# Two pairs of the first maxima beside the last feed-forward items, a lead of eight, an earlier first turn, and late low halves on GpSimd

**Profile.** How to read it: one execution, slowest core, us unless ns; L and a number is a source line. 1 busy time by engine, 2 the same in 40 slices (tenths; PEclk the granted TensorE clock), 3 DMA queues, 4 the chain that set the end, 5 groups by cost and what they waited for, 6 DMA issues and landing times.

```text
span 541.8 us, 16206 instructions
## 1 busy us (share of the span) xinstructions
PE 517.6 (96%) x6826; PEld 271.5 (50%) x6826; DVE 434.8 (80%) x783; ACT 365.6 (67%) x700; POOL 399.9 (74%) x197
## 2 busy tenths in 40 slices
PE   8889987889999999999999999999999999999997
PEld 8656642343454554454455445445545545333665
DVE  5567688999888888888888788888887882999753
ACT  4466634528777767877777677777777777977453
POOL 4105429905999999999999999999999999760110
PEclk9999999999999999999999999999999999999999
DMA  7000113740000012004000400400040040040011
GB/s 195 3 0 2 52 42 95 183 97 2 2 4 4 3 7 19 3 3 23 4 3 3 24 3 2 22 6 3 3 24 4 3 20 7 2 21 2 2 40 39
DMA packets 20794, 13.23 MB, mean 24 GB/s; under 512 B 10002, under 2 KB 18450, under 8 KB 20722
## 3 DMA queue, kind: packets, MB, share of 16 engines
q1 hardware_dynamic: 17826, 8.53, 12.6%
q0 software_dynamic: 1504, 2.82, 2.2%
q10 hardware_dynamic: 1392, 0.85, 0.6%
HBM read 2.59 MB, written 1.05 MB: 7 GB/s over the span
## 4 chain that ended last, share of the span: by engine, by line
PE 71%; DVE 19%; ACT 3%; DMA 2%; issue 2%; SPq 1%; POOL 1%; ACTq 0%; DVEq 0%
PE ps L1090 33%; PE ps L1183 17%; DVE mpart L827 5%; DVE mpart L825 5%; PE ps L1001 5%; PE ps L1200 4%; PE ps L1017 4%; PE ps L1204 3%; PE ps L1219 1%; DVE stats L651 1%; DMA orec<-orow 1%; PE ps L1026 1%; DVE bsum L864 1%; ACT prob L496 1%; ACT wide L485 1%
## 5 line engine op out<-in xcount | busy, mean ns | idle before, releaser
L827 DVE TENSOR_REDUCE mpart<-ps 128x1 f32<-128x512 f32 (+1 forms) x442 | 277.4, 690 | 47.1 <-PE ps L1090 39.5
L590 ACT ACTIVATE prob<-ps 128x512 f32<-128x512 f32 x512 | 266.8, 608 | 52.6 <-PE ps L1090 50.4
L456 POOL TENSOR_TENSOR bsum<-bsum,prob 128x1696 f32<-128x1696 f32 x56 | 213.5, 3813 | 8.0
L1090 PE MATMUL ps<-Qs,Ks 98*32 98x512 f16 x2048 | 179.1, 379 | 0.5 <-ACT V L577 0.2
L1090 PE MATMUL ps<-Ks,Qs 96*32 96x512 f16 x1744 | 159.1, 380 | 1.7 <-DVE mpart L827 1.0
L1183 PE MATMUL ps<-prob,V 128*32 128x512 f32 x1024 | 134.3, 592 | 0.7 <-ACT wide L595 0.6
L452 POOL TENSOR_TENSOR bsum<-prob 128x1696 f32<-128x1696 f32 x28 | 106.9, 3816 | 18.8 <-ACT prob L590 18.8
L1090 PEld LDWEIGHTS ps<-Qs,Ks 98*32 98x32 f16 x2048 | 61.7, 96 | 62.5 <-ACT prob L590 34.5
L412 POOL TENSOR_SCALAR wide<-x,rstd,shift 128x128 f32<-128x128 f32 x40 | 32.1, 814 | 79.4 <-DVE shift L688 79.4
L1090 PEld LDWEIGHTS ps<-Ks,Qs 96*32 96x32 f16 x1744 | 51.7, 95 | 72.4 <-DVE mpart L827 31.9
L1183 PEld LDWEIGHTS ps<-prob,V 128*32 128x32 f32 x1024 | 34.3, 110 | 25.1 <-issue 2.6
(11 more groups left out here) (121 smaller groups left out, 395.9 us busy)
## 6 DMA issues: line engine op xcount, KB each, us to landing
rcol<-osum SPq DMA_DIRECT2D x112, 2.0 KB, 1.8
orec<-orow SPq DMA_DIRECT2D x28, 64.0 KB, 5.6
x<-x_in SPq DMA_DIRECT2D x4, 256.0 KB, 5.1
Ks<-prob SPq DMA_DIRECT2D x32, 32.0 KB, 1.9
Ks<-prob POOLq DMA_DIRECT2D x6, 128.0 KB, 4.6
Ks<-prob SPq DMA_DIRECT2D x6, 128.0 KB, 4.6
Qs<-prob SPq DMA_DIRECT2D x6, 128.0 KB, 4.9
Qs<-prob POOLq DMA_DIRECT2D x6, 128.0 KB, 4.4
```

What stands on the lines that cost most here:

```text
L456: gp.tensor_tensor(total, total, gp_part(prob[:, s0 + n, :]), ALU.add).then_inc(s_add, 1)
L590: act.activation(prob[:, step % NP, j * BK:(j + 1) * BK], ps[:, ring_of_score(e), :], ACT.Exp, scale=SCALE).then_inc(s_p, 1)
L827: dve.reduce_max(mpart[:, col, j:j + 1], src.rearrange("p a b -> p (a b)"), axis=AX).then_inc(s_maxed, 1)
L1090: last = mm(ps[j * HD:(j + 1) * HD, bank, :], rows[:, j * HD:(j + 1) * HD], columns, start=True, stop=True)
```

**Old kernel.**

| what | us |
|---|---|
| median of 3 runs (543.1 to 546.31) | 545.18 |
| profiled execution, its own time | 543.64 |
| its span in the profile | 541.8 |
| PE busy in the span | 517.6 (96%) |
| DVE busy | 434.8 (80%) |
| ACT busy | 365.6 (67%) |
| POOL busy | 399.9 (74%) |

**Computes.**

```python
x = x + attn_a(layernorm(x))   # 16 "heads" on the feature axis: softmax over a 128 x 128 product
x = x + ffn(layernorm(x))      # two experts (relu), weights wi + lora, F = 512
x = x + attn_b(layernorm(x))   # 8 heads of 32, softmax over 2048 keys, scale 32 ** -0.5
x = x + ffn(layernorm(x))
```

**Modification.**

- First layer norm: ScalarE normalises block 0 and the last three tiles, VectorE three tiles, GpSimd six (before: ScalarE twelve, VectorE four). The products of all tokens come ahead of most of the transposes.
- The lead is 8 parts, not 12: 36 pairs ahead of step 0, and 440 single parts in the steps where there were 436.
- Pairs 0 and 1 are made in items 14 and 15 of the feed-forward.
- Chunk 0 is turned after one pair of chunk 1, not two; its second row goes by GpSimd's queue.
- For key blocks 1 to 3 ScalarE copies the bank to `kfull` as well, and GpSimd makes the low half, which VectorE did.
- The projections beside the pairs come in a new order (values among the others), from pair 6 to pair 31 (before: 4 to 36).

```diff
-    LEAD = 12
+    LEAD = 8
     WIDE = (PARTS + LEAD) // 2
...
+        FIRST_TILES = ((range(TB), range(TT - 3, TT)), (range(2 * TB, 2 * TB + 3),),
+                       (range(TB, 2 * TB), range(2 * TB + 3, TT - 3)))
+        EARLY = (14, 15)
+        COPIES = FIRST_KEYS[2:]
...
-        N_AUX, AUX_FROM = len(AUX) + KB // 2, 4
+        OTHER = [(0, 1, b) for b in range(1, NB)] + [(1, n, b) for n in range(2) for b in range(NB)]
+        AUX, ORDER = [], "oovooovovovovovovov"
+        N_AUX, AUX_FROM, AUX_TO = len(AUX), 6, 31
...
             c = first_part(m) // PARTS - 1
-            return c if c >= 0 and ends_part(m, PARTS * (c + 1) + 3) else None
+            behind = 3 if c else 1
+            return c if c >= 0 and ends_part(m, PARTS * (c + 1) + behind) else None
...
-        OUT_STEPS, TURN_STEPS = (STEPS - 17, STEPS - 16, STEPS - 3), (STEPS - 8, STEPS - 6)
+        OUT_STEPS, TURN_STEPS = (STEPS - 17, STEPS - 16, STEPS - 3), (STEPS - 7, STEPS - 5)
... SyncE
             def max_rows(c):
-                sp.wait_ge(s_mneg, 2 * c + 2)
-                for row, half in ((SK, mh), (SK + 1, ml)):
...
+                sp.wait_ge(s_mneg, 2 * c + 2 if c else 1)
+                for k, half in enumerate((mh, ml)):
+                    if c or k == 0:
+                        sp.dma_start(max_row(c, k), half[:, :]).then_inc(s_mrow, 16)
... GpSimd
+            for n, tiles in enumerate(FIRST_TILES[2]):
+                gp.wait_ge(s_ln[0], n + 1)
+                for t in tiles:
+                    gp.tensor_scalar(h[:, t, :], x[:, t, :], rstd[:, t:t + 1], shift[:, t:t + 1],
+                                     ALU.mult, ALU.add).then_inc(s_nrg, 1)
...
+                if m in COPIES:
+                    cols = slice(b * BK, (b + 1) * BK)
+                    gp.wait_ge(s_kfull, COPIES.index(m) + 1)
+                    gp.tensor_tensor(low[0][:, n, cols], kfull[:, :], high[0][:, n, cols], ALU.subtract).then_inc(s_klo, 1)
...
+            gp.wait_ge(s_mneg, 2)
+            gp.dma_start(max_row(0, 1), ml[:, :]).then_inc(s_mrow0, 16)
... ScalarE
                 act.copy(high[0][:, n, b * BK:(b + 1) * BK], ps[:, QB if n else LB, :]).then_inc(s_hi, 1)
+                if m in COPIES:
+                    if m != COPIES[0]:
+                        act.wait_ge(s_klo, COPIES.index(m))
+                    act.copy(kfull[:, :], ps[:, LB, :]).then_inc(s_kfull, 1)
... VectorE
                 for b in blocks_at(i, HALVES):
-                    low_first(FIRST_KEYS[b])
+                    if FIRST_KEYS[b] not in COPIES:
+                        low_first(FIRST_KEYS[b])
...
+                if i in EARLY:
+                    maximum(EARLY.index(i))
                 behind(i)
             add_result(NB - 1)
...
-            for m in range(WIDE):
+            for m in range(len(EARLY), WIDE):
                 maximum(m)
... TensorE
+            pe.wait_ge(s_nrm[0], TB)
+            products_of_tokens(0)
+            pe.wait_ge(s_nrg, TB)
+            products_of_tokens(1)
+            transposes(0, 0, 4)
+            pe.wait_ge(s_nrv[0], 3)
+            pe.wait_ge(s_nrg, TB + 2)
+            products_of_tokens(2)
+            pe.wait_ge(s_nrm[0], TB + 3)
+            products_of_tokens(3).then_inc(s_ap, 1)
+            transposes(0, 1, 5)
...
+                if i in TURNED2:
+                    turn_second(TURNED2.index(i) + 1)
+                if i in EARLY:
+                    first_reduces(EARLY.index(i))
+                behind(i)
```

More of the change, by code:

```diff
@@ L69, in build @@
         bsum = sb("bsum", [P, 2, CH])
+        kfull = sb("kfull", [P, BK])
         mpart, mcol = sb("mpart", [P, HPG * TB, NB]), sb("mcol", [P, HPG * TB])
@@ L127, in build @@
         s_pick, s_weffp, s_wh, s_wl = sem("s_pick"), sem("s_weffp"), sem("s_wh"), sem("s_wl")
-        s_st = sem("s_st")
+        s_st, s_nrg = sem("s_st"), sem("s_nrg")
         s_var, s_std, s_ln, s_nrm, s_nrv, s_tr = (
@@ L138, in build @@
         s_wkvp, s_wkv, s_qk, s_hi, s_lo = (sem(n) for n in ("s_wkvp", "s_wkv", "s_qk", "s_hi", "s_lo"))
+        s_kfull, s_klo = sem("s_kfull"), sem("s_klo")
         s_aux, s_auxc, s_lo1 = sem("s_aux"), sem("s_auxc"), sem("s_lo1")
         s_stack, s_lows = ([sem(f"{n}{m}") for m in range(7)] for n in ("s_stack", "s_lows"))
-        s_sm, s_maxed, s_mpt, s_mcol, s_mT, s_mneg, s_mrow = (
-            sem(n) for n in ("s_sm", "s_maxed", "s_mpt", "s_mcol", "s_mT", "s_mneg", "s_mrow"))
+        s_sm, s_maxed, s_mpt, s_mcol, s_mT, s_mneg, s_mrow, s_mrow0 = (
+            sem(n) for n in ("s_sm", "s_maxed", "s_mpt", "s_mcol", "s_mT", "s_mneg", "s_mrow", "s_mrow0"))
         s_se, s_p, s_pv = sem("s_se"), sem("s_p"), sem("s_pv")
@@ L165, in build, with slot_behind @@
         SLOTS = slot(NB - 1, HALVES) + 0 + 1
+        EARLY = (14, 15)
+        def slot_behind(m):
+            n = m - len(EARLY)
+            return ITEMS + n // 2 if n >= 0 and n % 2 == 0 and ITEMS + n // 2 < SLOTS else None
         BEHIND = (0, 0, 1, 0)
@@ L180, in build, with aux_block @@
         FIRST_KEYS, FIRST_QUERIES = (0, 2, 3, 4), 1
-        AUX = [(0, 1, b) for b in range(1, NB)] + [(1, n, b) for n in range(2) for b in range(NB)]
-        N_AUX, AUX_FROM = len(AUX) + KB // 2, 4
+        COPIES = FIRST_KEYS[2:]
+        OTHER = [(0, 1, b) for b in range(1, NB)] + [(1, n, b) for n in range(2) for b in range(NB)]
+        AUX, ORDER = [], "oovooovovovovovovov"
+        for n, kind in enumerate(ORDER):
+            AUX.append(("other" if kind == "o" else "values", ORDER[:n].count(kind)))
+        AT = [AUX.index(("other", n)) for n in range(len(OTHER))]
+        N_AUX, AUX_FROM, AUX_TO = len(AUX), 6, 31
+        def aux_block(a):
+            kind, n = AUX[a]
+            return OTHER[n][2] if kind == "other" else (2 * n + 1) // TB
+        TWO_BANKS = 6
         def aux_bank(a):
-            return (YB, QB)[a % 2] if a < 4 else (TR, LB, YB, QB)[a % 4]
+            return (YB, QB)[a % 2] if a < TWO_BANKS else (TR, LB, YB, QB)[a % 4]
         def aux_before(a):
@@ L215, in put_low, with max_row @@
                               half_of(low[g], n, hh, b0, b1)).then_inc(done, 16)
+        def max_row(c, k):
+            return Qs[SK + k:SK + k + 1, c % NB, HPG * (c // NB):HPG * (c // NB + 1), :].rearrange("o h q -> o (h q)")
         ALL, LOWER, UPPER = range(HPG), range(HPG // 2), range(HPG // 2, HPG)
@@ L260, in build @@
         LAST_TURN = (REDUCES - 1 - WIDE) // NB + 1
-        AUX_AFTER = [AUX_FROM + a * (WIDE - 2 - AUX_FROM) // (N_AUX - 1) for a in range(N_AUX)]
+        AUX_AFTER = [AUX_FROM + a * (AUX_TO - AUX_FROM) // (N_AUX - 1) for a in range(N_AUX)]
         def aux_after(m):
@@ L328, in _, with second_rows @@
                 put_high(sp, 0, n, 1, ALL, b, b + 1, s_stack[m])
-            sp.wait_ge(s_auxc, NB - 1)
+            sp.wait_ge(s_auxc, AT[NB - 2] + 1)
             put_high(sp, 0, 1, 0, ALL, 1, NB, s_stack[OTHERS])
             put_high(sp, 0, 1, 1, LOWER, 1, NB, s_stack[OTHERS])
-            for n in range(2):
-                sp.wait_ge(s_auxc, NB - 1 + NB * (n + 1))
+            def second_rows(n):
+                sp.wait_ge(s_auxc, AT[NB - 2 + NB * (n + 1)] + 1)
                 put_high(sp, 1, n, 0, ALL, 0, NB, s_stack[SECOND])
                 put_high(sp, 1, n, 1, LOWER, 0, NB, s_stack[SECOND])
+            second_rows(0)
             def max_rows(c):
-                sp.wait_ge(s_mneg, 2 * c + 2)
-                for row, half in ((SK, mh), (SK + 1, ml)):
-                    dst = Qs[row:row + 1, c % NB, HPG * (c // NB):HPG * (c // NB + 1), :].rearrange("o h q -> o (h q)")
-                    sp.dma_start(dst, half[:, :]).then_inc(s_mrow, 16)
+                sp.wait_ge(s_mneg, 2 * c + 2 if c else 1)
+                for k, half in enumerate((mh, ml)):
+                    if c or k == 0:
+                        sp.dma_start(max_row(c, k), half[:, :]).then_inc(s_mrow, 16)
             def sum_rows(u):
@@ L360, in _ @@
             max_rows(0)
+            second_rows(1)
             for c in range(NC - 1):
@@ L416, in low_rows @@
                 n, b = FIRST[m]
-                gp.wait_ge(s_lo, m + 1)
+                if m in COPIES:
+                    cols = slice(b * BK, (b + 1) * BK)
+                    gp.wait_ge(s_kfull, COPIES.index(m) + 1)
+                    gp.tensor_tensor(low[0][:, n, cols], kfull[:, :], high[0][:, n, cols], ALU.subtract).then_inc(s_klo, 1)
+                    gp.wait_ge(s_klo, COPIES.index(m) + 1)
+                else:
+                    gp.wait_ge(s_lo, m + 1)
                 put_low(gp, 0, n, b, b + 1, s_lows[m])
@@ L427, in _, with other_rows @@
                         low_rows(FIRST_QUERIES)
-            for a, (g, n, b) in enumerate(AUX):
+            def other_rows(g, n):
+                b0, done = (0, s_lows[SECOND]) if g else (1, s_lows[OTHERS])
+                put_low(gp, g, n, b0, NB, done)
+                put_high(gp, g, n, 1, UPPER, b0, NB, done)
+            for a, (g, n, b) in enumerate(OTHER):
```

(128 more changed lines are left out.)

**Estimate beforehand.** VectorE was taken to pace the stretch between the items and step 0, TensorE the steps; 545.2 - 2.2 (start) - 5.2 (that stretch) + 0.9 (parts) + 1.2 (late rows) = 539.9 us, range 534.8 to 545.0.

**Outcome.** New time over old: 0.9915, so faster.

The changed kernel takes 540.18 us (median of 4 runs, 539.41 to 540.74), the kernel before 544.83 us beside it (4 runs, 543.1 to 546.31): a ratio of 0.9915, 95% interval 0.9897 to 0.9934. The two profiled executions are 543.64 and 540.74 us, so the traces explain 2.9 us; the kernel before varies more from one execution to the next, and its profiled one is among its shortest, while that of the changed kernel is the longest of its four.

A forecast was written before the change was run, and what follows sets the result against it.

The forecast's parts named there:

- Two pairs fewer, 2.4 us saved: Between items and step 0, where VectorE sets the pace: two fewer pairs at 1.219 us each save 2.4 us.
- Early pairs fill one wait of VectorE, 1.0 us: The two early pairs mostly change places but fill VectorE's 0.96 us wait for the items' last product: 1.0 us.
- Some idle time less, 0.4 us: Between the items and step 0, some of VectorE's 1.5 us idle time may go: 0.4 us.
- Low halves off VectorE, 1.4 us: Between the items and step 0, two low halves leave VectorE: 1.4 us saved.
- Start, 2.2 us saved: Before the feed-forward: all tokens' products about 3 us sooner, part given back by transposes in the later chain; 2.2 us saved.
- Four parts more in the steps, 0.9 us: In the TensorE-limited steps, four parts that left the lead return at about 0.22 us each: 0.9 us added.
- rows landing late, 1.2 us: Chunks 1 to 6 turn one step later, so maxima rows just fit; put at 0.2 us a chunk, 1.2 us added.
- The margin of about 0.4 us: At the turns of chunks 1 to 6: some 4.3 us left for the 3.9 us the second row needs.
- The rival that I named: Rows some 2 us late at six chunks, TensorE stops 12 us, start gains nothing: 549 us; slower by over 0.5%: 0.11.

**Why the time was right and most of its terms were not.**

The forecast was 539.9 us, the time is 540.18 us. The direction and the main mechanism hold; that the number came so close is luck. Errors in the terms cancel, and the two traces show 3.0 us of the 4.65 us between the medians.

**Main cause.** Between the last relu of the feed-forward and the last pair of maxima ahead of step 0 VectorE's reductions set the pace, and this stretch went from 53.37 to 49.71 us, -3.66 us; no other stretch of the span gained as much as half a microsecond. From 1.2 us behind that relu on, VectorE was busy for 45.68 us in place of 49.11 and idle for 2.88 in place of 3.11. The largest share that is shown by itself is the shorter lead: with the lead alone put back to 12 parts the stretch was 2.36 us longer, the work of two pairs. The denser projections cost 1.1 us of the gain: spread up to pair 34 they made the stretch 48.60 us. With the two early pairs alone put back behind the items it was 2.25 us longer, but there a fall of TensorE's clock came in between. Undone together on paper, these and the 0.06 us of the low halves lead back to the kernel before (49.71 + 2.36 + 2.25 + 0.06 - 1.11 = 53.27 us against 53.37); that treats them as independent, which was not tried, and one of the terms holds time at half the clock.

**The terms, one by one.**

- *Two pairs fewer, 2.4 us saved:* right, 2.36 us.
- *Early pairs fill one wait of VectorE, 1.0 us:* that wait is gone, 0.96 us, as forecast. Whether they are worth more stays open. With them put back behind the items the stretch was 2.25 us longer: the wait was there again (1.0 us), and VectorE waited 1.5 us more for TensorE further on. In that execution the granted clock was 0.50 from 78.6 to 85.4 us, and VectorE's two longest waits (1.14 and 1.54 us) stood at 83.5 and 86.3 us.
- *Some idle time less, 0.4 us:* the wrong way; in front of the first 32 pairs VectorE idled for 2.3 us in place of 1.5.
- *Low halves off VectorE, 1.4 us:* this step failed; worth 0.06 us. With them back on VectorE its busy time rose by 1.0 us and its idle time fell by 1.0 us. The halves had lain where VectorE would have waited for TensorE anyway: in the changed kernel it waits 1.17 us at 88 us, behind two projections in a row on TensorE, and 0.59 us at 91 us; with the halves back these were 0.84 us and nothing. VectorE was not the only limit of the stage, and a term read from busy time alone assumed that it was.
- *Start, 2.2 us saved:* this step failed; 0.17 us in the profiled executions. From the statistics of the third block of tokens to the end of the products the new order took 7.26 us (8.56 to 15.82), the old one 8.37 us (7.89 to 16.26): 1.1 us, not 3. The reason is an order that the forecast overlooked: VectorE scales the first eight tiles only behind the statistics of the third block, so ScalarE began on them at 9.77 us in place of 7.85, TensorE's first products came at 11.57 us, and the products of all tokens and four transposes follow one another from there to 15.82 us. The last tiles were ready at 13.48 us, the last 16 products, 1.79 us, began at 14.03 us; so even without that order some 0.5 us more was to be had (an estimate from these two times). In this execution the third block came 0.67 us later, and the three transposes now inside the later chain gave back 0.28 us, where the forecast allowed 0.8. In four other traces of this start the tokens came earlier and the first relu at 29.1 to 30.1 us; in one of them the last tokens landed as in the kernel before (8.67 against 8.68 us, its third block 0.9 us sooner), and the first relu came at 29.56 us, 1.3 us sooner.
- *Four parts more in the steps, 0.9 us; rows landing late, 1.2 us:* between steps 3 and 108 the two kernels take the same time to 0.02 us, and TensorE waits 0.6 us for rows in all, where it waited 0.4 us. The margin of about 0.4 us that the forecast counted on was thin: at two of the six turns it priced the load of the chunk's first weights waited for the row, 0.3 and 0.4 us, but the first score came at most 0.06 us later than at the others. Steps 108 to 112 took 12.09 us against 11.41, but 12.17 us with the lead put back, so the four parts are not shown to cost that.
- *Not in the sum at all:* TensorE's clock. It fell to 0.50 at the start of the steps, which then took 9.02 us up to step 3 in place of 7.78 us, +1.24 us, a third of the gain. When TensorE's gaps ahead of the steps were filled with matmuls whose result is not read, the clock stayed at 1.00 and the stretch was 7.78 us again, so the clock is the cause; the filling cost as much as it won.

The rival that I named, rows 2 us late at each chunk, did not come about. Between the two profiled executions the span differs by 3.0 us; the medians differ by 4.65 us, and where the other 1.7 us lie no trace shows. The executions of the kernel before spread with TensorE's mean granted clock: in 22 of them beside the experiments, those at 0.999 and 1.000 took 543.66 to 545.3 us, those at 0.994 548.66 to 549.35 us.

**Before the clock fell.** Ahead of the steps of the changed kernel TensorE was busy for 1.14 to 1.24 of every 2 us, in short bursts, and then the granted clock was 0.50. This agrees with the Trainium skill, *TensorE: Matmul & The Clock Gate*, section "A second HAM failure mode: psum-queue depth-cycling", which tells of a kernel whose clock went up and down because TensorE was idle briefly and often between groups of matmuls. How thin is too thin is not shown: from 74 to 80 us the same TensorE was busy for 1.01 to 1.55 of every 2 us, and the clock stayed at 1.00.

**What to carry to other kernels.**

Price an edit in a stage paced by one engine by that engine's work and by its idle time together: work taken away just ahead of a wait for another engine is worth nothing (with the low halves 1.0 us of busy time became 1.0 us of idle time). When work beside a VectorE-paced stage is packed closer, look at what it leaves TensorE with at its end; a thin stretch just before a TensorE-bound one cost a third of what the stage had won. Before the difference of two traces is put down to an edit, compare the granted clock in both, stretch by stretch: without the early pairs 1.5 us of new waits stood beside a clock of 0.50 that the other trace did not have. And cut the executions at fixed events: here start and end moved by 1 to 4 us from one execution to the next, as much as the change itself.

**What the runs showed of the hardware.**

*The clock at the very start.* In one execution TensorE was idle for 1.96 us between its warming matmuls and the first products; the granted clock was then 0.50 from 12.5 to 15.9 us, and the first relu came at 32.05 us. In the five others of that start it was idle there for 1.31 us or less, the clock stayed at 1.00, and the first relu came at 29.12 to 30.70 us.

*VectorE and GpSimd hold each other up.* A VectorE addition of 128x8 values, two inputs, usually 0.17 us, took 2.84 us in the kernel before and 1.97 us after, at the second layer norm's first line near the end. The timeline before and after (GpSimd's two additions end at 463.53 and 460.72 us):

```profile
455.76 7.77 POOL L456 TENSOR_TENSOR bsum<-bsum,prob 128x1696 f32<-128x1696 f32 x2
...
460.72 2.84 DVE L670 TENSOR_TENSOR mean<-stats 128x8 f32<-128x8 f32 x1
```

```profile
452.96 7.76 POOL L511 TENSOR_TENSOR bsum<-bsum,prob 128x1696 f32<-128x1696 f32 x2
...
458.79 1.97 DVE L730 TENSOR_TENSOR mean<-stats 128x8 f32<-128x8 f32 x1
```

Each ends with GpSimd's addition, and the chain of waits of the kernel before runs through it. The other way round, with the projections spread up to pair 34:

```profile
483.66 2.28 DVE L931 TENSOR_TENSOR bsum<-bsum,prob 128x2048 f32<-128x2048 f32 x1
483.67 3.40 POOL L500 TENSOR_TENSOR wide<-wide,orec 128x512 f32<-128x512 f32 x1 [5.99 <-DMA orec<-orow]
```

GpSimd's multiplication, 1.30 us in the chain of the changed kernel, came 0.01 us behind a VectorE addition and took 3.40 us; TensorE waited for it, its granted clock was 0.50 from 487.8 to 491.2 us (the 16 products next in the chain took 3.25 us, 2.02 in the changed kernel), and the end of that execution was 3.9 us longer. This is what the Trainium skill says in *SBUF — State Buffer*, section "SBUF: two separate sides": between a VectorE instruction with two inputs in SBUF and a GpSimd instruction that reads SBUF, the shared port pair goes to whichever starts first, for its whole length, and the other blocks. The rows agree: VectorE's two additions end 0.03 and 0.04 us behind GpSimd's, and GpSimd's multiplication ends 1.1 us behind VectorE's addition. So the end of this kernel can hang on which of the two engines comes first, in that execution by a hundredth of a microsecond.
